# Re-ordering the prologue of a one-core graph layer, with the short superblock moved first

## The diff under test

The chunks' statistics and scales are put ahead of and between the parts of the tile search, and the keys of the first groups ahead of the last low part and of most turned copies. GpSimd no longer casts the dst rows (VectorE subtracts from the integers directly), and the cast of the src rows follows the second pair of window loads. The item bases come from a strided DMA in place of a product with the identity, and are read into registers without the runtime comparison of their bounds. The superblock of 36 groups is the first and no longer the last, so sums and items start at tick 20 in place of 26. Keys of the later groups are made from tick 24 on, the checks of the input later and further apart. The sums of the last superblock are spread over six ticks with finals between them, and up to four finals stand behind the last tick.

```diff
@@ -44,7 +44,8 @@
 
     TURNED_EARLY = 10
     TURN_AT = {2 * n: TURNED_EARLY + n for n in range(2 * CHUNKS - TURNED_EARLY)}
-    CLEAR_AT = {66: 0, 70: 1, 74: 2, 78: 3}
+    CLEAR_AT = {80: 0, 82: 1, 84: 2, 86: 3}
+    KEYS_AT = {24: (1, 0), 27: (1, 1), 30: (1, 2), 33: (1, 3), 39: (2, 0), 42: (2, 1), 45: (2, 2), 48: (2, 3)}
...
@@ -54,7 +55,9 @@
     SBN = SBG * GN
     GROUPS = 804
     NSB = -(-GROUPS // SBG)
-    SB_SIZE = [min(SBG, GROUPS - s * SBG) for s in range(NSB)]
+
+    SB_SIZE = [GROUPS - (NSB - 1) * SBG] + [SBG] * (NSB - 1)
+    SB_GROUP = [sum(SB_SIZE[:s]) for s in range(NSB + 1)]
...
     HOTS = GROUPS // HB
+
+    SB_END = [SB_GROUP[s + 1] // 2 for s in range(NSB)]
+
+    def superblock(t):
+        s = next(s for s in range(NSB) if t < SB_END[s])
+        return s, t - SB_GROUP[s] // 2
     COUNT_BATCHES = 44
     COUNTED = COUNT_BATCHES * BATCH
...
+    LAST_TILE = SB_GROUP[NSB - 1] * GN // P
     QUADS = [(q, min(q + 4, TILES)) for q in range(0, TILES, 4)]
     QUADS = [part for q0, q1 in QUADS for part in ([(q0, LAST_TILE), (LAST_TILE, q1)] if q0 < LAST_TILE < q1 else [(q0, q1)])]
     NQ = len(QUADS)
 
 
 
-    FIRST_ITEM = SBP + 2
+    FIRST_ITEM = SB_END[0] + 2
     ITEM_AT = {}
...
@@ -123,11 +132,10 @@
 
     SUM_AT, SUM_ADD_AT = {}, {}
     for s in range(NSB):
-        first = SBP * (s + 1) + 2
-        ticks = range(first, min(first + SBP - 3, PAIRS)) if s < NSB - 1 else range(PAIRS + 1, PAIRS + 3)
+        ticks = range(SB_END[s] + 2, min(SB_END[s + 1] - 1, PAIRS)) if s < NSB - 1 else range(PAIRS + 1, PAIRS + 7)
         for n, t in enumerate(ticks):
             SUM_AT[t] = (s, n * SUMS // len(ticks), (n + 1) * SUMS // len(ticks))
-        SUM_ADD_AT[min(SBP * (s + 2) + 1, PAIRS + 1) if s < NSB - 1 else PAIRS + 4] = s
+        SUM_ADD_AT[min(SB_END[s + 1] + 1, PAIRS + 1) if s < NSB - 1 else max(ticks) + 1] = s
 
...
@@ -431,6 +438,7 @@
                 c0, c1 = c * CT, c * CT + full_tiles(c)
                 sp.dma_start(hx[:, c0:c1, :], node_tiles(x, c0, c1)).then_inc(s_x[c], 16)
             sp.dma_start(hx[0:LAST, TILES - 1, :], x[(TILES - 1) * P:nodes, :]).then_inc(s_x[CHUNKS - 1], 16)
+            sp.dma_start(base_i[0:1, 0:FULL], at(dst, 0, [[edges, 1], [BATCH, FULL]]), allow_slow_non_contiguous=True).then_inc(s_base, 16)
             sp.dma_start(rows_i[0:FULL, :], dst[0:FULL * BATCH].rearrange("(n e) -> n e", e=BATCH)).then_inc(s_dst, 16)
             sp.dma_start(srcs_i[0:GATHERS, :],
...
@@ -562,9 +570,7 @@
                 rest = int(c > 0)
                 gather(win_d[:, c, :], from_dst, start_i[:, c:c + 1], s_wind[rest])
                 gather(win_s[:, c, :], from_src, start_i[:, c:c + 1], s_wins[rest])
-                if c == 0:
-                    pool.wait_ge(s_dst, 16)
-                    pool.tensor_copy(rows[0:FULL, :], rows_i[0:FULL, :]).then_inc(s_rowsf, 1)
+                if c == 1:
                     pool.wait_ge(s_src, 16)
                     pool.tensor_copy(srcs[0:GATHERS, :], srcs_i[0:GATHERS, :]).then_inc(s_srcf, 1)
 
...
@@ -669,14 +675,12 @@
                 if c + 1 < CHUNKS:
                     deviation(c + 1)
                 high_part(c)
+            float_lanes(0)
+            for k in range(2):
+                copy_turned_h(k)
+            copy_lanes(0, cnt[1], 0)
             copy_idx()
-            for k in range(4):
-                copy_turned_h(k)
-            float_lanes(0)
-            for k in range(4, 6):
-                copy_turned_h(k)
-            copy_lanes(0, half[1], 3 * P)
-            for k in range(6, TURNED_EARLY):
+            for k in range(2, TURNED_EARLY):
                 copy_turned_h(k)
 
...
@@ -696,15 +700,15 @@
                                    cnt[t % 2][:, 0:2 * KEYW].rearrange("p (n a) -> p a n", a=TILES)).then_inc(s_cntc, 1)
                 if t in TURN_AT:
                     copy_turned_h(TURN_AT[t])
-                if t == 13:
+                if t == 9:
                     copy_rel()
-                if t == 40:
+                if t == 26:
                     float_lanes(1)
-                if t == 45:
+                if t == 38:
                     copy_lanes(1, made, 0)
-                if t == 47:
+                if t == 41:
                     float_lanes(2)
-                if t == 52:
+                if t == 53:
                     copy_lanes(2, made, 0)
                 if t in CLEAR_AT:
                     clear_middle(CLEAR_AT[t])
...
-            def find_tiles():
-
+            def first_of_tiles():
                 dve.wait_ge(s_first, 32)
                 then(nc.vector.tensor_copy(firsts[:, :], first_tiles[:, :, 0]))
-                for c in range(FTC):
+
+            def find_tiles(c0, c1):
+
+                for c in range(c0, c1):
                     last = nc.vector.tensor_scalar(later[:, c, :], group5, firsts[:, c:c + 1], None, ALU.is_gt)
-                last.then_inc(s_later, 1)
+                if c1 == FTC:
+                    last.then_inc(s_later, 1)
 
             def index_tiles():
...
             def rel_of_rows():
-                dve.wait_ge(s_rowsf, 1)
-                then(nc.vector.tensor_copy(lo[0:FULL, :], rows[0:FULL, :].rearrange("n (j e) -> n j e", j=J)[:, :, 0]))
+                dve.wait_ge(s_dst, 16)
+                then(nc.vector.tensor_copy(lo[0:FULL, :], rows_i[0:FULL, :].rearrange("n (j e) -> n j e", j=J)[:, :, 0]))
                 for j in range(J):
-                    r = rows[0:FULL, j * SPAN:(j + 1) * SPAN]
-                    nc.vector.tensor_scalar(r, r, lo[0:FULL, j:j + 1], None, ALU.subtract)
+                    span = slice(j * SPAN, (j + 1) * SPAN)
+                    last = nc.vector.tensor_scalar(rows[0:FULL, span], rows_i[0:FULL, span], lo[0:FULL, j:j + 1], None, ALU.subtract)
+                then(last)
+
+            def shift_of_rows():
                 then(nc.vector.tensor_tensor(spread[0:FULL, :].rearrange("n (j w) -> n j w", j=J),
                                              lo[0:FULL, :].unsqueeze(2).broadcast_to([FULL, J, W1]),
...
@@ -762,11 +772,6 @@
                 nc.vector.tensor_scalar(tail_rel[0:TROWS, :], tail_d[0:TROWS, :], tail_lof[0:TROWS, 0:1], None,
                                         ALU.subtract).then_inc(s_trel, 1)
 
-            def take_bases():
-                dve.wait_ge(s_relT, 1)
-                dve.wait_ge(s_relc, 3)
-                nc.vector.tensor_copy(base_i[0:1, 0:FULL], turned[1][0:1, 6 * FULL:7 * FULL]).then_inc(s_basec, 1)
-
             def statistics(c):
                 dve.wait_ge(s_x[c], 16 if c < CHUNKS - 1 else 32)
...
@@ -790,11 +795,13 @@
                 nc.vector.scalar_tensor_tensor(out=h16[:, t, 1, :], in0=hx[:, t, :], scalar=0.0, in1=h16[:, t, 0, :],
                                                op0=ALU.max, op1=ALU.subtract).then_inc(s_lo, 1)
 
-            def find_starts():
-                for c in range(GCH):
+            def find_below(c0, c1):
+                for c in range(c0, c1):
                     dve.wait_ge(s_near[c], 16)
                     last = nc.vector.tensor_scalar(near_lt[:, c, :], near[:, c, :], first_node[:, c:c + 1], None, ALU.is_lt)
                 then(last)
+
+            def find_starts():
                 then(nc.vector.tensor_reduce(within[:, :], near_lt, AX, ALU.add))
                 then(nc.vector.scalar_tensor_tensor(out=start[:, :], in0=at_tile[:, :], scalar=float(P), in1=within[:, :],
...
@@ -926,7 +933,7 @@
                     bases[region].clear()
                     n = min(4, (FULL if i >= COUNT_BATCHES else COUNT_BATCHES) - i)
                     _, got = nc.values_load_multi_w_load_instructions(base_i[0:1, i:i + n], engines=DVE_ENGINE, min_val=0,
-                                                                      max_val=nodes - 1)
+                                                                      max_val=nodes - 1, skip_runtime_bounds_check_because="dst holds nodes, from 0 to nodes - 1")
                     for k in range(n):
                         bases[region][i + k] = got[k]
...
@@ -975,22 +982,32 @@
                 xs = xs[:, 0:q1 - q0, :].rearrange("p t f -> p (t f)")
                 nc.vector.scalar_tensor_tensor(out=xs, in0=o, scalar=0.0, in1=xs, op0=ALU.max, op1=ALU.add).then_inc(s_fo, 1)
 
-            find_tiles()
+            nc.vector.tensor_copy(iota_key[:, :, :], iota[:, 0:KEYW].unsqueeze(2).broadcast_to([P, KEYW, 2]))
+            first_of_tiles()
+            find_tiles(0, 4)
             statistics(0)
+            scales(0)
+            find_tiles(4, FTC)
+            statistics(1)
             index_tiles()
-            scales(0)
-            statistics(1)
-            nc.vector.tensor_copy(iota_key[:, :, :], iota[:, 0:KEYW].unsqueeze(2).broadcast_to([P, KEYW, 2]))
             for c in range(1, CHUNKS):
+                scales(c)
                 if c + 1 < CHUNKS:
                     statistics(c + 1)
-                scales(c)
-                low_part(c - 1)
```

(113 more changed lines are left out.)

## What the kernel has to compute

```python
# x: 6250 x 128, edge_attr: 106250 x 128, src, dst: 106250 (sorted by dst, every node has a self loop)
h = relu(layernorm(x))
agg_src = segment_sum(h[src], dst)
agg_edge = segment_sum(edge_attr, dst)
out = x + relu(concat([h, agg_src, agg_edge], axis=1) @ W.T + b)
```

## Where the time went without the edit

| | |
|---|---|
| time, median of 3 runs | 491.53 us (491.33 to 491.58) |
| the profiled execution's own time | 493.72 us |
| its span in the trace | 491.9 us |
| PE (TensorE) busy | 426.4 us (87%) |
| DVE (VectorE) busy | 350.6 us (71%) |
| ACT (ScalarE) busy | 302.1 us (61%) |
| POOL (GpSimd) busy | 347.5 us (71%) |
| chain of waits: PE, POOL, DVE, issue, ACT, DMA | 68%, 9%, 8%, 5%, 5%, 3% |

### Profiler output for the unedited kernel

One profiled execution on the slowest core, in us unless ns is written; L12 is line 12 of the kernel. 1 busy time (PEld: TensorE's weight loads), 2 busy tenths in 40 slices (PEclk: granted clock), 3 DMA queues, 4 the chain that ended last, 5 costly groups with the idle time before them and its releaser, 6 DMA issues.

```text
span 491.9 us, 14023 instructions
## 1 busy us (share of the span) xinstructions
PE 426.4 (87%) x5370; PEld 351.6 (71%) x5370; DVE 350.6 (71%) x941; ACT 302.1 (61%) x597; POOL 347.5 (71%) x340
## 2 busy tenths in 40 slices
PE   1005777799899999999999999999999999998995
PEld 1005535578688878887887788878887888887894
DVE  6994767797876877677777767777778678766611
ACT  8859874366875676466655755666567456664510
POOL 2647688777777877777777777777777777777700
PEclk9999958799999999999999999999999999999999
DMA  9876314456667676776776768767777686765211
GB/s 233 207 218 174 83 43 134 143 167 200 181 210 225 197 209 213 216 221 192 234 202 202 196 207 246 215 183 229 214 203 233 174 259 200 226 193 152 57 49 29
DMA packets 74555, 90.61 MB, mean 184 GB/s; under 512 B 7719, under 2 KB 69224, under 8 KB 74487
## 3 DMA queue, kind: packets, MB, share of 16 engines
q1 hardware_dynamic: 63767, 68.47, 46.2%
q0 software_dynamic: 10720, 21.20, 16.3%
HBM read 83.24 MB, written 6.40 MB: 182 GB/s over the span
## 4 chain that ended last, share of the span: by engine, by line
PE 68%; POOL 9%; DVE 8%; issue 5%; ACT 5%; DMA 3%; DVEq 1%; SPq 0%; ACTq 0%
PE bank L1203 27%; PE bank L1248 16%; PE bank L1164 10%; POOL gathered L550 8%; PE bank L1192 4%; PE bank L1222 2%; PE bank L1224 2%; PE bank L1179 2%; PE bank L1223 2%; ACT hx L625 2%; DVE hot L954 2%; ACT counts L695 2%; DMA counts<-in_dst,at_tile_i 1%; POOL counts L550 1%; PE bank L1129 1%
## 5 line engine op out<-in xcount | busy, mean ns | idle before, releaser
L550 POOL DMA_INDIRECT gathered<-h_dram,idx x300 | 314.7, 1049 | 92.4 <-issue 92.1
L695 ACT CAST counts<-bank 128x490 f16<-128x490 f32 x402 | 228.1, 575 | 97.6 <-PE bank L1248 87.5
L1203 PE MATMUL bank<-counts,h 128*128 128x240 f16 (+1 forms) x1666 | 223.9, 265 | 0.0
L1203 PEld LDWEIGHTS bank<-counts,h 128*128 128x128 f16 x1666 | 160.0, 97 | 14.8
L1248 PE MATMUL bank<-hot 128*128 128x245 f16 x804 | 157.7, 279 | 14.8 <-DVE hot L960 7.3
L954 DVE TENSOR_TENSOR hot<-key,iota_key 128x980 f16<-128x980 f16 x201 | 133.5, 664 | 34.1 <-PE bank L1248 31.9
L1248 PEld LDWEIGHTS bank<-hot 128*128 128x128 f16 x804 | 69.1, 101 | 48.2 <-issue 24.4
L960 DVE TENSOR_TENSOR hot<-lane,iota_lane 128x512 f16<-128x512 f16 x201 | 84.4, 420 | 0.0
L941 DVE TENSOR_TENSOR agg<-agg,bank 128x104 f32 x96 | 25.0, 261 | 64.1 <-PE bank L1192 52.8
L687 ACT COPY part<-bank 128x128 f32<-128x128 f32 x96 | 25.4, 265 | 66.8 <-PE bank L1164 46.0
L1164 PE MATMUL bank<-edge_rows,onehot 128*32 128x128 f32 x1662 | 61.6, 281 | 0.0
(11 more groups left out here) (140 smaller groups left out, 279.3 us busy)
## 6 DMA issues: line engine op xcount, KB each, us to landing
edge_rows<-in_edge_attr SPq DMA_DIRECT2D x69, 768.0 KB
gathered<-h_dram,idx POOLq DMA_INDIRECT x300
x_ring<-in_x SPq DMA_DIRECT2D x11, 256.0 KB
result<-x_ring SPq DMA_DIRECT2D x11, 256.0 KB, 2.5
hx<-in_x SPq DMA_DIRECT2D x6, 448.0 KB, 6.8
h_dram<-h SPq DMA_DIRECT2D x6, 448.0 KB
agg<-in_dst SPq DMA_DIRECT2D x1, 414.0 KB
gathered<-in_dst SPq DMA_DIRECT2D x1, 384.0 KB
```

What stands on the lines that cost most here:

```text
L550: pool.indirect_dma_start(out=dest, out_offset=None, in_=table, in_offset=bass.IndirectOffsetOnAxis(ap=index, axis=0)).then_inc(done, 16)
L695: nc.scalar.copy(counts[s % 2][:, :, 2 * GN * n:2 * GN * (n + 1)], cnt[t % 2][:, 0:2 * KEYW].rearrange("p (n a) -> p a n", a=TILES)).then_ ...
L1203: last = nc.tensor.matmul(sums[s % 2][:, 0:SB_SIZE[s] * GN], h16[:, n // 2, n % 2, :], counts[s % 2][:, n // 2, 0:SB_SIZE[s] * GN], start= ...
```

## Measured

Slower: a run takes 0.85% more time than it did.

The kernel after takes 495.56 us (median of 5 runs, 494.42 to 497.07), the kernel before 491.53 us (491.33 to 491.70). The ratio is 1.0085, with a 95% interval of 1.0061 to 1.011: the change makes the kernel 0.85% slower, which is small, but clear of the noise. The single runs of the kernel after spread over 2.7 us, those of the kernel before, taken beside them, over 0.4 us. The profiled execution after took 495.56 us, with a span of 493.8 us; the profiled one of before, with 493.72 us, lay 2.2 us above its own median, so the two traces differ by only 1.9 us in span, and what is read from them is the place of the loss more than its size.

What follows compares the result with a forecast made beforehand. GpSimd's gathers were taken to bound the kernel once TensorE starts earlier. Net gain 5 - 2 - 1 + 0.5 (interleaving) = 2.5 us, giving 489.0 us, within 485.5 to 491.8.

Steps and rivals of the forecast that it cites:

- The first counts start 6 to 8 us earlier: Before the loop: first pair of counts, at 52.91 us before, starts 6 to 8 us earlier through ScalarE's 5.09 us wait and reordering.
- GpSimd decides once TensorE starts sooner: Along the loop: GpSimd led by only 4.4 us at the last full batch; TensorE would outrun the gathers, leaving GpSimd deciding.
- The gathers start 0.5 to 1 us earlier: GpSimd's start: loses a 1.48 us cast and 1.27 us idle, look-ups start about 3 us later; gathers gain 0.5 to 1 us.
- TensorE takes the last batch as it lands, 5 us earlier than before: End of the gathers: last batch lands at about 462 us and TensorE takes it there instead of at 467.01; 5 us won.
- the larger last sums: Last superblock, growing from 36 to 48 groups: 98 matmuls at 240 columns, about 2 us more.
- the tail's stall: End of the kernel: the tail's gather costs a stall of 0.5 to 1.5 us, entered as 1 us.
- gives back 0.5 us: Net sum of the forecast: interleaving wins 0.5 us.
- The strongest way to a slower end: Near look-ups land 4 us or more later, shifting all gathers, plus larger last sums: about 493.5 us; slower had chance 0.14.

## Afterwards

### Why the prediction was wrong

The main cause of the measured 4 us: the change saves 9 to 10 us by its prologue and loses 9 to 10 us by the new order, in which the short superblock comes first and the items, sums and finals move with it. What is left over is that the faster start makes TensorE meet GpSimd's gathers, whose stream did not start earlier; that costs 4 to 5 us. The measurements behind it, in us (in brackets the distance to the kernel before of the same sitting):

| | old order | new order |
|---|---|---|
| old prologue, all gathers | 491.53 | 501.58 (+9.1) |
| new prologue, all gathers | 496.69 (+4.2) | 495.56 (+4.0) |
| old prologue, 11 of 12 gathers | 491.51 (-1.0) | not run |
| new prologue, 11 of 12 gathers | 481.46 (-10.1) | 491.66 (-0.8) |

"11 of 12 gathers" leaves out one row gather of every twelve, with TensorE's products as many as before, so that GpSimd's stream is shorter and no batch is late. "New prologue" stands for everything but the order: the earlier keys, the moved checks, the cheaper register loads, and the last sums spread over six ticks. The parts of it were not told apart. The runs were made in three sittings, in which the kernel before took 491.53, 492.5 and 491.52 us, so differences between sittings are sure to about 1 us.

- *The first counts start 6 to 8 us earlier.* Too much: they start 4.6 us earlier (48.35 us for 52.91). The lead grows behind them. With the old order and 11 of 12 gathers, TensorE takes batch 4 at 138.1 us with the new prologue and at 147.2 with the old, and keeps these 9 us. Part of that can be TensorE's clock: the granted clock between 53 and 140 us was 0.92 on average in the one and 0.88 in the other, which makes some 14 and 21 us at the lower of its two levels (0.50 of full speed, 1.2 GHz; an estimate from these means). In both it fell behind a stretch in which TensorE was busy 3.1 to 3.6 of every 5 us, and with the old prologue once more at 90 us, behind 5 us with 2.5 busy.
- *GpSimd decides once TensorE starts sooner.* Right with the old order, and underrated; in the kernel after itself only up to batch 13, behind which TensorE waits for no gather. With the old order, the new prologue and all gathers the kernel takes 496.69 us, and with one gather in twelve left out 481.46 us. In the traces TensorE takes batch 23 13.9 us later with all gathers (449.17 us for 435.27): 10.5 us are waits for gathers, and some 3.4 us are lost in two stretches at the lower clock behind two of them (an estimate, from mean clocks of 0.66, 0.82 and 0.83 in three stretches of 5 us).
- *The gathers start 0.5 to 1 us earlier.* Slightly off: 53.19 us after, 53.26 before. The look-ups were put off by 3.3 us, as forecast, and that ate the cast and the idle time that were saved. The gathers end where they did (last full issue at 457.99 us, before 458.17).
- *TensorE takes the last batch as it lands, 5 us earlier than before.* This is the first step that failed. It was read from the two ends of the stream alone: the time when the last batch lands, and the time when the old kernel took it. That holds only if TensorE keeps its lead up to the end. The lead was 12.9 us at batch 1, the second. At batch 23 TensorE was 2.4 us later than before the change, and took the last one 2.6 us earlier only because the stretch between these two batches had become 4.9 us shorter, in the main by a final of four tiles (2.9 us of TensorE) that had moved from there to behind the loop. Where the lead went is seen with 11 of 12 gathers, against the kernel before with the same cut: with the old order it is 13.0 us at batch 1, 9.1 at batch 4 and 9.9 at batch 23; with the new order 13.3, 8.3 and -0.6. So 4 to 5 us go by batch 4 in either order, and 9 to 10 us go to the new order behind it; with all gathers TensorE is 4.1 us later still at batch 23 (449.86 us for 445.76), by its 4.2 us of waits for gathers. The step failed with the old order too: there TensorE waits for batch 22 until 432.97 us, has 36 us of its own work up to the last batch, and takes that 8 us after its issue ended (469.22 and 460.9 us).
- *The order costs 2 us by the larger last sums and 1 us by the tail's stall, and gives back 0.5 us.* This is the second step that failed, and the larger one: a cost of 9 to 10 us was put at 2.5, and in the wrong place. (The row that the 2 us were worked out from, 49 matmuls of 180 columns in 3.96 us, gives 2.6.) From batch 23 to the end of the span nothing changed (44.4 us before, 43.9 us after). With 11 of 12 gathers the order costs 10.2 us (481.46 to 491.66), and all of it ahead of batch 23: some 7 us are waits of TensorE ahead of the counts (9.1 us against 2.4 in the same stretch), most of them for VectorE's one-hots. The forecast had priced the order by its sums and not by what now meets in one tick of VectorE's stream. Putting VectorE's part of a final behind the next one-hots gave back 2.5 to 3.3 us (488.35 us). The rest of the order's cost was not taken apart.
- *The strongest way to a slower end was said to be near look-ups that land 4 us later, with 493.5 us.* The time was slower, but not by this way: the look-ups started 3.3 us later, and the gathers at the same time.

Three things stay open. With the old order, the new prologue and all gathers, the kernel is 4 to 5 us slower than the kernel before. Their traces differ by only 1.8 us (493.7 us for 491.9), as the profiled execution of the kernel before took 2.2 us more than its median; the stream of gathers starts 0.2 us later (53.49 and 53.26 us) and ends the last full batch 1.8 us later (460.9 for 459.1), its 300 issues taking 316.3 us in place of 314.7. Why they took longer was not tested. Nor was it tested what in the order costs the rest. And the old prologue with the new order was not run with fewer gathers; in its trace TensorE waits for gathers 0.2 us.

What would have told the lost lead: when two engines nearly tie, an earlier start of one is worth little until the other starts earlier as well. Here, with the old order, it was worth 9 to 10 us with the shorter stream and nothing with the whole one. It would not have told the cost of the order.

### What to carry to other kernels

Before an engine is given a head start, follow its slack to the other engine along the whole loop, batch by batch, and not only at the end: here, a lead that met a paced stream was spent there. Where one engine's program order mixes several cycles (groups, items, finals), shifting one against the others is a change of its own; look for the tick in which their long parts meet, and let what another engine waits for go first. To price a suspected stream, take a twelfth of it away in both kernels: what each gains tells which one it holds up (here 4 to 5 us in the kernel after, at most 1 us in the kernel before).

### What the runs showed of the hardware

The pace of the gathers isn't fixed: it depends on what VectorE does meanwhile. In the trace of the kernel before, of the 268 gathers issued between 100 and 460 us, the 29 that met no VectorE instruction of SBUF operands alone took 0.94 us each (at most 0.95), and the 192 that met such instructions for over 0.5 us took 1.07 us on average; all 109 that took longer than 0.95 us met one. In the kernel before with the new order alone it was 0.94 and 1.11 us. Gathers beside the finals' operations, which read PSUM, took at most 0.95 us. The Trainium skill, "SBUF — State Buffer", section "SBUF: two separate sides", says that VectorE and GpSimd share a port pair that one of them holds for a whole instruction, and that DMAs issued from GpSimd can be held up by it while descriptors are written. But it says so of VectorE's 2-port perf modes, and of two SBUF inputs only against a GpSimd operation that reads SBUF; here the operations are comparisons of two SBUF inputs (from 135 us on there are no others, and 96 gathers took longer than 0.95 us). So the trace shows that these gathers are slowed, and not that the port pair is the cause. The stream's length goes with what VectorE does beside it: the issues of 300 gathers took 314.7 us in the kernels before and after, 316.3 us with the old order and the new prologue, and 322.2 us with the new order and the old prologue. Whether this also makes the wider spread of the single runs was not tried.

A wait of TensorE can cost more than its length. With the old order, the new prologue and all gathers, waits of 2.72 and 2.15 us for gathers were followed by some 3 us at a granted clock of 0.50 each, with TensorE busy throughout; behind a wait of 3.67 us in the same trace (until 107.45 us), and behind the 2.71 us in the kernel after (until 287.22 us), the clock stayed at 1.00. What decides it is open.
